# SyncE's order in a cross-attention pipeline: x2 and its transposed parts are stored ahead of a later batch's context load

**Profile.** The page is one execution under the profiler, slowest core; times in us unless marked ns, Lnnn a source line. Parts: engine busy times, 40 slices in busy tenths (PEclk is TensorE's granted clock), DMA queues, the critical chain, the costliest instruction groups (busy, mean ns, idle before and its releaser), DMA issues. The chain is left out here.

```text
span 1030.0 us, 19460 instructions
## 1 busy us (share of the span) xinstructions
PE 851.1 (83%) x6042; PEld 685.9 (67%) x6043; DVE 636.0 (62%) x1479; ACT 474.3 (46%) x1098; POOL 403.4 (39%) x421
## 2 busy tenths in 40 slices
PE   3588888887888785788778978869997999999993
PEld 2455555555555443678677877758886899988883
DVE  5367777776677630264655466676654777857776
ACT  1125665666566652245444545323542555533443
POOL 4333233423343000466655565107772000037773
PEclk8569999999999856799999899989998999999998
DMA  2888999998999714454455344135754555534543
GB/s 71 209 205 188 228 257 241 221 241 240 233 220 223 196 42 90 74 99 98 99 123 116 97 95 145 61 105 187 259 189 147 169 169 163 169 109 136 176 127 99
DMA packets 194421, 162.67 MB, mean 158 GB/s; under 512 B 82480, under 2 KB 179376, under 8 KB 191280
## 3 DMA queue, kind: packets, MB, share of 16 engines
q1 hardware_dynamic: 177712, 134.50, 51.2%
q0 software_dynamic: 6144, 16.79, 5.1%
q10 hardware_dynamic: 10496, 10.49, 3.4%
HBM read 81.91 MB, written 75.37 MB: 153 GB/s over the span
## 5 line engine op out<-in xcount | busy, mean ns | idle before, releaser
L598 DVE TENSOR_REDUCE neg_m<-ps_s 128x2 f32<-128x512 f32 x256 | 169.0, 687 | 42.5 <-PE ps_s L352 42.4
L488 ACT ACTIVATE probs<-ps_t 128x512 f32<-128x512 f32 x256 | 147.0, 598 | 79.4 <-PE ps_t L358 75.6
L352 PE MATMUL ps_s<-k_stack,q_stack 48*128 48x256 f32 x512 | 121.4, 341 | 52.7 <-DVE neg_m L598 41.5
L352 PEld LDWEIGHTS ps_s<-k_stack,q_stack 48*128 48x128 f32 x512 | 78.5, 200 | 110.2 <-DVE neg_m L598 55.5
L111 PE MATMUL ps_f<-w_cross,w_sgu 128*128 128x512 f32 x552 | 135.1, 395 | 0.6 <-issue 0.6
L2045 POOL DMA_INDIRECT w_gu<-expert_outputs,pos x64 | 64.8, 1012 | 153.3 <-DMA expert_outputs<-low 134.8
L358 PE MATMUL ps_t<-q_stack,k_stack 49*128 49x256 f32 x512 | 122.7, 347 | 2.5 <-ACT probs L488 2.5
L111 PEld LDWEIGHTS ps_f<-w_cross,w_sgu 128*128 128x128 f32 x552 | 102.0, 191 | 20.3 <-issue 0.7
L111 PE MATMUL ps_g<-w_qkv,x_hl 128*128 128x512 f32 (+1 forms) x384 | 89.6, 382 | 18.8 <-DVE w_qkv L524 11.5
L111 PEld LDWEIGHTS ps_g<-w_qkv,x_hl 128*128 128x128 f32 x384 | 64.8, 209 | 36.3 <-DVE w_qkv L524 11.1
L358 PEld LDWEIGHTS ps_t<-q_stack,k_stack 49*128 49x128 f32 x512 | 79.3, 203 | 7.2 <-issue 5.3
(11 more groups left out here) (208 smaller groups left out, 1714.9 us busy)
## 6 DMA issues: line engine op xcount, KB each, us to landing
stacks<-q_hl SPq DMA_DIRECT2D x48, 256.0 KB, 2.8
stacks<-k_hl SPq DMA_DIRECT2D x48, 256.0 KB, 3.5
q_stack<-stacks SPq DMA_DIRECT2D x32, 384.0 KB, 6.4
k_stack<-stacks SPq DMA_DIRECT2D x32, 384.0 KB, 9.7
expert_rows<-no_rows ACTq DMA_DIRECT2D x16, 640.0 KB, 5.7
low<-expert_rows SPq DMA_DIRECT2D x79, 128.0 KB, 2.1
expert_outputs<-low SPq DMA_DIRECT2D x79, 128.0 KB, 1.8
heads_out<-o_sb SPq DMA_DIRECT2D x32, 256.0 KB, 9.7
```

The costliest lines, as they stand in the source:

```text
L352: by_query = pe.matmul(ps_s[n % 2][:, k * N:(k + 1) * N], q[q_rows, slab, k * P:(k + 1) * P], kk[q_rows, slab, :], start=True, stop=True)
L488: act.activation(probs[:, n % RING], ps_t[n % 2].rearrange("p (t q) -> p t q", t=TT), ACT.Exp).then_inc(exp_done, 1)
L598: dve.tensor_reduce(neg_m[c][:, :, row], ps_s[n % 2].rearrange("p (t k) -> p t k", t=TT), AX.X, ALU.max, negate=True).then_inc(max_done, 1)
```

**Old kernel.**

| | us |
|---|---|
| median of 3 runs | 1030.16 |
| lowest and highest run | 1021.17 and 1032.04 |
| the profiled execution | 1032.13 |
| its span, first to last instruction | 1030.0 |
| PE busy in the span | 851.1 (83%) |
| DVE busy | 636.0 (62%) |
| ACT busy | 474.3 (46%) |
| POOL busy | 403.4 (39%) |

**Computes.**

```python
q = x @ Wq.T + bq
k = context @ Wk.T + bk
v = context @ Wv.T + bv
attn = softmax(q @ k.T / sqrt(256))
x = layernorm(x + attn @ v)
```

**Patch.**

`load` is cut in two. `load` keeps the two transfers of `heads` and the one of `xr` with their waits. The wait for `c_lo` and the transfer of `cT` become `load_context`, which SP calls in step -1 right behind `load`, as before, and in every other step at the end, behind the stores of x2 and its parts.

```diff
                 sp.dma_start(xr[b.par][:], one(x_dram, b, "o p t d -> p (o t) d")).then_inc(xr_in[b.par], 16)
+
+            def load_context(b):
                 if b.least(2):
                     sp.wait_ge(c_lo, b.n - 1)
                 sp.dma_start(cT[b.par][:], cT_dram[:, :, bass.ds(b.n * N, N)]).then_inc(cT_in[b.par], 16)
...
                 if i.static and i.n == -1:
                     load(i + 1)
+                    load_context(i + 1)
...
                     for part in range(2):
                         sp.dma_start(x2T_hl[part].rearrange("(c p) t -> p c t", p=P)[:, :, bass.ds(r.n * N, N)],
                                      x2_hl[:, part].bitcast(F32)).then_inc(x2T_out, 16)
+                if (i + 2).inside():
+                    load_context(i + 2)
```

**Estimate beforehand.** Bound: a ring through SP, DVE waiting for x2's store, 12 intervals of 14.6 us. Steps 2 to 15 fall from 186.79 to 145.6, 41.2 less; from 1032.13 or 1030.16 that gives 990.9 or 989.0, said 990, range 977 to 1000.

**Effect.** Change in run time: -4.5%.

| | before | changed |
|---|---|---|
| median of 4 runs, us | 1031.1 | 981.75 |
| lowest and highest, us | 1021.17 and 1032.53 | 976.62 and 989.58 |
| profiled execution: span, us | 1030.0 | 982.4 |

The changed kernel takes 0.9548 of the time before, with a 95% interval from 0.9456 to 0.9639. Measured again, with the changed kernel unaltered, the medians were 988.37 (6 runs) and 1026.53 for the kernel before (11 runs), a ratio of 0.9621 from 0.9573 to 0.9669. Medians take in all runs; the ratios leave out the slow ones, those more than 1.5% above the fastest run of their kernel.

The account below looks back on a forecast made before the run.

Parts of the forecast that it names:

- The wait to judge: DVE's line 1195 waited 46.5 us in 12 steps for x2's store, queued behind SP's wait; claimed gone.
- The length of a step: Cross-attention step without the delay, read from step 2 on TensorE, POOL and DVE: 11.2 us; delayed intervals took 14.6.
- the interval: From step 2's start to step 15's on DVE's line: 186.79 us before, 145.6 forecast.
- The sum: Step 2 to step 15: 13 x 11.2 = 145.6 us for 186.79, 41.2 less; what is behind only shifts.
- The store's place and its spare time: SP issues x2's store at about 462.2, signal 2.88 later at 465.1; DVE wants it at 468.3: 3.2 us spare.
- The rule against it: By ring order x2's store signals only after `heads` and `xr`; loads through by 463.2, so the gain stays 41.2 us.
- The cover of `heads`: Loads of `heads` land by 454.3 with the longest landing, 7.1 us, against their use at 455.21.
- The pace: TensorE sets the undelayed step's pace: PE busy 14.06 of 14.43 us from 445.87 to 460.30.
- The clock: TensorE's granted clock near 1.00 from 460 on; rivals 0.85 (997 us, chance 0.08) and 1.2 GHz (1080, chance 0.02).

Follow-up runs that it names:

- x2's store alone: Changed kernel's order for x2's store only, ahead of the context's load; parts' stores stay behind it, against the kernel before: 988.08 us, ratio 0.9619.
- the parts' stores alone: Only the two parts' stores go ahead of the context's load, x2's store stays behind it, against the kernel before: 1034.02 us, ratio 1.0081.
- the kernel with the shorter root: Changed kernel with GpSimd's negated mean, between x2's statistics and its shift, moved to VectorE behind its line for the queries: 987.8 us, ratio 0.9556.
- The experiment that used up 3.7 us: Changed kernel with its three stores reordered: the two parts first, then x2, then the context's load: 988.6 us, ratio 0.962.

**Why the prediction was right.**

The time, 981.75, lies inside the stated range, 8 us below the predicted 990. By its steps:

- *The wait to judge.* DVE's wait for the store of x2 was the one cost of SP's order: two buffers for x2 and x2's store alone each give the whole gain, the parts' stores alone none. The 114.2 us of the earlier trace rows were never the price.
- *The length of a step.* Read from step 2 as 11.2, measured as 11.16; only the last two steps of the interval, 10.90 and 11.00, were shorter. The one step of the trace before that had all the work and no wait told it.
- *The sum.* 41.2 us forecast for the interval, 42.16 measured. The profiled spans differ by 47.6: 2.57 arose before step 2 and 2.87 behind step 15 (397.34 and 394.47). I take neither for the change's: step 2's start moves by 14 us between profiles, and the part behind step 15 lies from 394.3 to 396.8 in the eight experiments whatever the order. Of the 2.87, 1.55 are step 16, which took 14.79 at a clock of 0.87 before and 13.24 at 1.00 after; the kernel with the shorter root, at 1.00 through its loop too, took 14.80 there, at 0.87. So the 8 us by which I was high are mostly the luck of these runs; measured again, the median was 988.37.
- *The store's place and its spare time.* Issue 0.13 us behind the norm, as forecast. It landed 2.3 to 2.4 us after its issue, where I took 2.88 from issue to DVE's start, read from a store with the context's load just ahead (not each of the stores of the earlier trace rows had one, as I wrote: the last four, in steps 14 to 17, have none). So it had 521.40 - 515.44 - 2.3 = 3.7 us to spare, not 3.2. The experiment that used up 3.7 us brought the wait back.
- *The rule against it.* The store stands behind `heads` and `xr` in SP's queue. By the order of rings and signals that the page "DMA: Bandwidth & Descriptors" (the Trainium skill, section Queues, rings and completion order) states, it would signal only when they are through. In the changed kernel `xr` is issued at 513.42 and lands 3.6 us later by the row below, at 517.0, and the store, issued at 515.44, signals at 517.7: in that order, with the loads through 1.6 us behind the store's issue where I had 1.0, but with nothing lost. By the rule and by the row the time is the same, as forecast. The row is that of the transfers from 440 to 580 us of the changed kernel (KB each, median us to landing), so 517.0 is an estimate from the median:

```profile
xr<-in_x SPq DMA_DIRECT2D x12, 256.0 KB, 3.6
```

- *The cover of `heads`.* I gave it 0.9 us at worst. It held, and the run that moved these loads behind the stores shows that it was needed: reciprocals waited about 5 us a step.
- *The pace.* I said that TensorE sets it. It is busy 97% of the loop, but the ring over x2's root was the last to end, and with that shortened, a wait for x1's norm on DVE took over 0.1 us a step below it. That TensorE's work alone takes 11.2 is not shown.
- *The clock.* At 1.00 through the loop, as forecast. That it followed the idle time, and cost next to nothing of its own in the old order, was shown by keeping it up there for no gain.

**What to carry to other kernels.**

Ask of a queue's long wait not how long it is, but what is queued behind it and who waits for that: the wait of 114 us was worth 42, all through one transfer of 256 KB a step. A store that frees a single buffer belongs ahead of a load that has steps of cover, and a load with little cover belongs ahead of both; a second buffer does the same for the price of memory. Price a fallen clock by where the slowed products lie: it was worth next to nothing while another ring set the pace, and some 1.2 us a step where the first product lay on the ring. The first or last steps of a pipeline, which lack the wait, can show in the trace of before what the step will be, as here.

**What the runs showed that I had not expected.**

Most of the spread between the profiles arises ahead of cross-attention: its first load of `heads` is issued between 392.5 and 407.2 us over ten profiles, and its step 2 starts between 435.48 and 449.95, while the interval from step 2 to step 15 repeats to 0.01 us in two executions of the changed kernel. What moves in self-attention no run of this case was made to show.
